# Decoder layer on eight cores: the scan's state factor in its coefficients, the skip term on TensorE, one root pair per join, experts ahead of routing, and a new scheduler table

## The chip, the cores and the metric

The kernel runs on the eight cores of one Trainium2 chip. The metric is the device time of one execution, in microseconds, by the slowest core. Two cores share one of four batch entries and exchange nothing: each computes what it needs of the tokens before its own. The profile is taken of one execution, on every core.

## The reference

The input is x (4 x 1024 x 256) and a context of 154 rows per batch entry. Three parts follow each other, each with a residual, each on a normalised copy of the tokens:

```python
x = x + mamba(layernorm(x));  x = x + cross_attention(layernorm(x), ctx);  x = x + block(layernorm(x))
# mamba: u = rmsnorm(x, norm_w); x_in, z = split(u @ in_proj_w); x_in = silu(x_in)
#   a = sigmoid(x_in @ A_proj_w + b); B = x_in @ B_proj_w; C = x_in @ C_proj_w
#   h[t] = a[t] * a_base * h[t-1] + B[t] * x_in[t]      (512 channels, 16 states each)
#   y = (h . C + D * x_in) * silu(z);  out = x + y @ out_proj_w
# block: causal attention of 16 heads on a second layernorm, then the mixture of experts:
#   h2 = layernorm(a); logits = h2 @ Wr + br; the best two of 8 experts, softmax over them: w
#   mid = gelu(h2 @ e_w1 + e_b1);  eo = mid @ e_w2 + e_b2;  out = sum_e w_e * eo_e + a
```

All eight experts are computed for every token and weighted by w, which is zero but for two. A layernorm of a layernorm (or an rmsnorm of one) needs two reciprocal square roots: of v + 1e-5, and of the variance that the first norm leaves, v / (v + 1e-5), plus the second's epsilon.

## The kernel before

**Two programs.** Even cores run the program `EARLIER`: they scan three quarters (of 256 tokens) and own the queries of tiles 0 to 4 (128 tokens each), in two halves of three and two tiles. Odd cores run `LATER`: they scan four quarters and own tiles 5 to 7. So an even core has more of the mixture, an odd one more of scan and attention. Names in the profile begin with early_ and late_.

**The plan.** The order of all work is written out before the kernel is built. `Plan` runs a small model of the four engines (`Clock`), with costs from the tables `WORK_US`, `PE_US` and `OUT_US`, and weaves generators: the scan's quarters (`early`, `latter`, `scan`), the attention's streams (reads, joins, rows, first and second pass, ends) and, with the lowest rank, `mixture`. Every engine, and SP, which issues the DMAs, then goes through the items of the plan that concern it in that one order. An item waits on semaphores for its inputs and its PSUM banks. So the tables change no instruction, but their order and which bank each uses.

**A quarter of the scan.** TensorE computes x_in, z, B, C and the decay. VectorE builds products of decays within chunks of eight tokens (`m_decay`, four stages): F (growing from the chunk's middle), zx (the inverse, times x_in), and per chunk kappa (from its start to its middle), F7 (from its middle to its end) and P7, their product. `m_fold` makes F*z and (D*x_in)*z. Then come `m_rep` (B and C laid out for the states), `m_zT` (zx transposed) and `m_G`, and for two groups of 256 channels: `m_U` (TensorE's product times F7 is laid into V), `m_W` (GpSimd: P7 times the state's power), `m_scan` (VectorE's scan over 32 chunks, V <- W*V + V), `m_H` (VectorE: the chunks' states times kappa, into J), `m_J` (J transposed by TensorE, copied to JT by ScalarE), `m_y` (products of JT, of zx transposed and Gm; VectorE multiplies them by F and adds (D*x_in)*z). `m_out` projects the quarter. V and zx have one buffer, so `m_U` waits until J is made, and `m_decay` until zx of the quarter before is transposed.

**Joins.** `join_cross`, `join_self` and `join_mixture` take a half of the tokens from one part to the next. A root is `rsqrt` on GpSimd, a power of -0.5. A self join (and the scan's head) has two: `s_start` with the first root, `s_norm1` (VectorE forms the variance after the first norm, GpSimd the second root), `s_norm2` (VectorE applies both), then `s_turn` on TensorE.

**Mixture.** `join_mixture` goes r_norm, r_turn, h2 (the tokens in two fp32r parts), logits, route, w_turn, store of the shares, e_bias; then the half counts as mixed. Only then may `up` steps (six products, gelu on ScalarE, two parts on VectorE) of this half start; `down` follows two steps behind, and at an expert's end `take_in` multiplies by the shares, which SP has read back from DRAM.

**Filling.** `share.fills` names places in the plan and a count of bf16 products that compute nothing there; they wait for the bank of the item behind them:

```python
def fill_idle(key):
    use = uses[key]
    wait_free(pe, use)
    for _ in range(share.fills[key]):
        nc.tensor.matmul(PS[:, use.bank, :], ident_bf[:], ident_bf[:, 0:1].to_broadcast([P, BANK]),
                         start=True, stop=True)
```

## Time and profile before

| | us |
|---|---|
| median of three runs | 636.63 (634.04 to 637.83) |
| profiled execution, whole | 633.24 |
| its span, slowest core (core 4) | 629.3 |
| spans of the even cores 0, 2, 4, 6 | 627.9, 629.1, 629.3, 627.5 |
| spans of the odd cores 1, 3, 5, 7 | 624.9, 619.8, 619.2, 622.9 |
| TensorE, VectorE, ScalarE, GpSimd busy on core 4 | 566.3, 413.0, 252.3, 174.6 |

The span runs from the first to the last instruction of a core. Busy shares are means over stages with different limits: the stages of core 4 are the scan (to 162 us), attention (to about 386), attention beside the first experts (to 476) and experts alone. On core 1 they are the scan (to 206), attention (to 458), the join (to 483) and the experts.

### The profile page before, as it was taken

To read this page: it belongs to the slowest core of one execution; us is meant where nothing else is said; L and a number is where in the kernel's file an instruction comes from. 1 tells how busy PE (TensorE), PEld (TensorE's weight loads), DVE (VectorE), ACT (ScalarE), POOL (GpSimd) and SP (SyncE) were. 2 spreads that over 40 slices of the span, in tenths; PEclk is the share of its full clock that TensorE was granted. 3 is DMA by queue.
4 is the path that set the end of the run, shared out by engine and by line. 5 is a ranking of instruction groups with operands and counts; after the bars stand their busy time and mean duration, and the time that the engine had idled before them with its cause. 6 is when DMAs were issued, how large, how long until landed. Compare 5 with 4: busy or idle time off the path is not lost.

```text
span 629.3 us, 9793 instructions; the slowest of 8 cores (619.2 to 629.3 us)
## 1 busy us (share of the span) xinstructions
PE 566.3 (90%) x3759; PEld 440.1 (70%) x3780; DVE 413.0 (66%) x873; ACT 252.3 (40%) x491; POOL 174.6 (28%) x148
## 2 busy tenths in 40 slices
PE   7999799989777898878887978998999999999997
PEld 2768578556432454554543645997999999999996
DVE  5796888778560657683857651686666665657654
ACT  2432132002037364117351557455544444444751
POOL 1452031113160001200000001463643333344880
PEclk9999999989957889999898887999999999999999
DMA  7302000000440120442022101333432324242650
GB/s 237 78 15 51 1 1 1 1 0 20 122 147 19 26 51 27 123 114 69 17 76 57 58 29 34 97 114 112 133 116 55 119 56 135 69 89 72 216 174 21
DMA packets 42530, 46.45 MB, mean 74 GB/s; under 512 B 8729, under 2 KB 32620, under 8 KB 42476
## 3 DMA queue, kind: packets, MB, share of 16 engines
q1 hardware_dynamic: 42479, 45.78, 25.3%
q8 instruction: 31, 0.51, 0.3%
q14 instruction: 20, 0.16, 0.1%
HBM read 41.90 MB, written 3.86 MB: 73 GB/s over the span
## 4 chain that ended last, share of the span: by engine, by line
PE 59%; DVE 20%; ACT 5%; issue 3%; POOL 1%; DMA 0%; DVEq 0%; POOLq 0%
PE early_PS L1740 18%; PE early_PS L1724 17%; DVE early_mx L2291 4%; PE early_PS L1632 3%; PE early_PS L1610 3%; PE early_PS L1757 3%; DVE early_oT L2320 2%; PE early_PS L1316 2%; PE early_PS L1478 2%; ACT early_qs L1885 2%; PE early_PS L1579 1%; PE early_PS L1463 1%; PE early_PS L1643 1%; DVE early_V L2204 1%; DVE early_J L2216 1%
## 5 line engine op out<-in xcount | busy, mean ns | idle before, releaser
L2593 POOL TENSOR_TENSOR early_w<-early_w_in,early_w 128x512 fp32r<-128x512 f32 x96 | 123.2, 1293 | 173.3 <-ACT early_w L1926 172.9
L1740 PE MATMUL early_PS<-early_mid,early_w 128*128 128x384 f32 (+1 forms) x768 | 129.4, 311 | 1.4 <-DVE early_mid L2472 1.4
L1724 PE MATMUL early_PS<-early_h,early_w 128*128 128x384 f32 (+1 forms) x768 | 128.9, 310 | 0.6 <-DVE early_totals L2489 0.6
L1740 PEld LDWEIGHTS early_PS<-early_mid,early_w 128*128 128x128 f32 x768 | 116.0, 191 | 2.3 <-DVE early_mid L2472 1.7
L1724 PEld LDWEIGHTS early_PS<-early_h,early_w 128*128 128x128 f32 x768 | 115.8, 189 | 2.2 <-issue 1.2
L2470 DVE CAST early_mid<-early_PS 128x384 fp32r<-128x384 f32 (+1 forms) x96 | 57.7, 601 | 88.4 <-ACT early_PS L1937 88.3
L1937 ACT ACTIVATE early_PS<-early_PS,early_eb 128x384 f32<-128x384 f32 (+1 forms) x128 | 61.5, 500 | 113.0 <-PE early_PS L1724 112.7
L2291 DVE TENSOR_REDUCE early_mx<-early_PS 128x2 f32<-128x308 f32 (+5 forms) x104 | 55.2, 581 | 35.3 <-PE early_PS L1579 20.0
L1757 PE MATMUL early_PS<-early_ident_bf 128*128 128x512 bf16 x220 | 58.6, 410 | 18.8 <-DVE early_mx L2291 11.1
L1897 ACT ACTIVATE early_pt<-early_PS 77x384 f32<-77x384 f32 (+5 forms) x136 | 57.5, 490 | 42.4 <-PE early_PS L1610 22.4
L1926 ACT CAST early_w<-early_w_in 128x512 fp32r<-128x512 f32 x96 | 58.5, 616 | 13.2 <-DMA early_w_in<-in_L_ffn_e_w 12.7
L2472 DVE TENSOR_TENSOR early_mid<-early_PS,early_mid 128x384 fp32r<-128x384 f32 (+1 forms) x96 | 57.8, 602 | 3.3
L1757 PEld LDWEIGHTS early_PS<-early_ident_bf 128*128 128x128 bf16 x241 | 23.9, 103 | 44.8 <-DVE early_mx L2291 11.4
L2521 POOL TENSOR_TENSOR early_sc<-early_sc,early_half 128x3 f32<-128x3 f32 (+1 forms) x8 | 6.6, 830 | 155.2 <-DVE early_sc L2396 71.9
L1610 PE MATMUL early_PS<-early_qs,early_keys 99*128 99x256 bf16 (+4 forms) x192 | 42.3, 311 | 6.4 <-ACT early_qs L1885 4.0
L1610 PEld LDWEIGHTS early_PS<-early_qs,early_keys 99*128 99x128 bf16 (+1 forms) x192 | 19.5, 113 | 26.1 <-issue 8.1
L1579 PE MATMUL early_PS<-early_keys,early_qs 96*128 96x154 bf16 (+3 forms) x208 | 34.1, 275 | 4.0 <-DVE early_mx L2291 2.6
L1579 PEld LDWEIGHTS early_PS<-early_keys,early_qs 96*128 96x128 bf16 x208 | 18.7, 107 | 19.9 <-issue 8.3
L1885 ACT CAST early_qs<-early_PS 3x768 bf16<-3x768 f32 (+1 forms) x24 | 20.1, 862 | 30.4 <-PE early_PS L1595 30.3
L2557 POOL TENSOR_TENSOR early_W<-early_P,early_w_mamba 128x512 f32<-128x512 f32 x12 | 16.0, 1356 | 30.9 <-DVE early_V L2204 30.9
L2320 DVE RECIPROCAL early_oT<-early_PS 128x384 f32<-128x384 f32 (+1 forms) x8 | 17.3, 2157 | 10.6 <-PE early_PS L1643 10.6
L1632 PE MATMUL early_PS<-early_pt,early_va_or_context 128*17 128x256 f32 (+5 forms) x256 | 20.5, 397 | 3.7 <-ACT early_pt L1897 3.6
(256 smaller groups left out, 744.1 us busy)
## 6 DMA issues: line engine op xcount, KB each, us to landing
early_w_in<-in_L_ffn_e_w SPq DMA_DIRECT2D x96, 256.0 KB, 3.2
early_shares<-early_w_store SPq DMA_DIRECT2D x8, 192.0 KB, 3.3
early_keys<-early_k_store SPq DMA_DIRECT2D x8, 144.0 KB, 2.8
early_keys<-early_k_store SPq DMA_DIRECT2D x12, 96.0 KB, 2.6
early_w_mamba<-in_L_attn_in_proj_w SPq DMA_DIRECT2D x1, 1024.0 KB, 6.5
early_w_mamba<-in_L_attn_A_proj_w SPq DMA_DIRECT2D x1, 1024.0 KB, 5.7
early_shares<-early_w_store SPq DMA_DIRECT2D x8, 128.0 KB, 4.1
early_qs<-early_xq_store SPq DMA_DIRECT2D x8, 96.0 KB, 2.6
```

Source lines behind the costliest of these rows:

```text
L1579: m = nc.tensor.matmul(banks(use)[:, base + c0:base + c1], queries(s, n, slice(0, ROWS))[:, j, t * P:(t + 1) * P], keys(s, n, j, c0, c1)[0 ...
L1610: m = nc.tensor.matmul(banks(use)[0:ksz, base + a:base + w], keys(s, n, j, k0, k0 + ksz)[0:STACKED], queries(s, n, slice(0, STACKED))[:, j ...
L1724: m = nc.tensor.matmul(banks(use)[:, i * w:(i + 1) * w], w1[:, load % 2, k, a, f * P:(f + 1) * P], h2[:, k, bb, c0:c0 + w], start=(k == 0 ...
L1740: m = nc.tensor.matmul(banks(use)[:, k * stride:k * stride + w], w2[:, load % W2S, f, a, k * P:(k + 1) * P], mid[:, n % (LAG + 1), bb, i * ...
L1757: nc.tensor.matmul(PS[:, use.bank, :], ident_bf[:], ident_bf[:, 0:1].to_broadcast([P, BANK]), start=True, stop=True)
L1897: nc.scalar.activation(pt[0:ksz, index % PTS, j0 % 2:j0 % 2 + per, a:w], banks(use)[0:ksz, 0:per * w].rearrange("p (j k) -> p j k", j=per) ...
L1926: nc.scalar.copy(piece_to(load, i, 0), piece_from(load, i)).then_inc(hi_made, 1)
L1937: m = nc.scalar.activation(part, part, ACT.Gelu, bias=eb1[:, e, f:f + 1])
L2291: nc.vector.tensor_reduce(mx[:, unit(s, n) % 2, t, j0:j0 + per], src, AX.X, ALU.max).then_inc(evicted["dve"], 1)
L2470: middle.step(nc.vector.tensor_copy(hi, gelu))
L2472: nc.vector.tensor_tensor(lo, gelu, hi.bitcast(F32), ALU.subtract).then_inc(evicted["dve"], 1)
L2593: nc.gpsimd.tensor_tensor(piece_to(load, i, 1), piece_from(load, i), piece_to(load, i, 0).bitcast(F32), ALU.subtract).then_inc(lo_made, 1)
```

## The change

- The scan's coefficients take the factor kappa in. V now holds the state times kappa of the next chunk: K7 = F7 times the next chunk's kappa (times 2^64, `LIFT`, which the tables for W and C take out again) stands for P7 in W and for F7 in U; the state carried to the next quarter is multiplied by kappa of its first chunk. So J is a mere copy of V in another layout, and `m_H` moves from VectorE to ScalarE. V has two buffers; J's layout is (h, k) instead of (k, h).
- The skip term D*x_in enters `m_y` as one more product, of diag(D) and zx (F undoes the inverse decay in zx); diag_D is made once by ScalarE. The product (D*x_in)*z and the addition after `m_y` go. zx has two buffers.
- `both_norms` forms both variances at once, v + 1e-5 and v*(1 + eps) + eps*1e-5; the power of the second is the product of both roots. One call of GpSimd has both. `m_norm1` and `s_norm1` go.
- `up` may be planned from the time that h2 is ready; only the share's read waits until the half is mixed.
- The three tables of costs are new. The filling tables go: while it plans, `stay_busy` puts filling where TensorE is idle for 0.9 us or more: between the scan's tables and the first products with the values into bank 7, without a wait; later only where the bank of the item was free before the gap began.
- m_xT and m_xs lie in memory that the keys and queries use later. ScalarE's eviction of `m_in` waits for zx, for the parts or for `m_A` and `m_bc`, no longer for the end of `m_y`.

```diff
+LIFT = 2.0 ** 64
+IDLE, SLACK, FILL = 0.9, 0.5, 0.225
-WORK_US = {... "xin_parts": 2.5, "m_xs": 1.1, "tables": 7.0, "m_decay": 4.0, "m_scan": 1.68, "m_H": 1.3, ...
+WORK_US = {... "xin_parts": 2.4, "m_xs": 0.8, "tables": 9.2, "m_decay": 2.6, "m_scan": 2.45, "m_H": 1.15, ...
-PE_US = {... "m_in": 6.12, "m_z": 1.7, "m_bc": 3.06, "m_A": 7.82, ... "m_y": 3.96, "m_out": 6.12, ... "up": 0.98, "down": 1.3, ...
+PE_US = {... "m_in": 3.6, "m_z": 3.1, "m_bc": 1.45, "m_A": 5.9, ... "m_y": 3.7, "m_out": 3.6, ... "up": 1.42, "down": 1.42, ...
+    def stay_busy(self, start, free, *key):
+        idle = start - self.pe_end
+        if self.spare and idle >= IDLE:
+            self.items.insert(-1, ("busy", int((idle - SLACK) / FILL), None))
+        elif self.warm and free <= self.pe_end - SLACK and idle >= IDLE:
+            self.items.insert(-1, ("busy", int((idle - SLACK) / FILL), key))
...
-            scaled.append(self.work("dve", WORK_US["m_H"], "m_H", q, p, after=done))
+            scaled.append(self.work("act", WORK_US["m_H"], "m_H", q, p, after=done))
...
-                yield 0.0, lambda: max(self.room(), 0.0 if self.done["mixture"] >= need else NEVER)
+                yield 0.0, lambda: max(self.room(), self.h2_ready.get(half, NEVER))
                 if n == share.starts[job + 1] - 1:
+                    yield 0.0, self.after_done(("mixture", half + 1))
                     self.add("share", job)
...
+                    m = nc.tensor.matmul(banks(use)[:, k * TQ:(k + 1) * TQ], diag_D[:, p * KP + k, :],
+                                         zx[:, q % 2, p * KP + k, :], start=False, stop=True, skip_group_check=True)
...
+            def both_norms(sc, moments, eps, made):
+                own.step(nc.vector.tensor_scalar(sc[:, 3], moments[:, :, 1], 1.0 + eps, eps * 1e-5, ALU.mult, ALU.add))
+                nc.vector.tensor_scalar(sc[:, 2], moments[:, :, 1], 1e-5, None, ALU.add).then_inc(made, 1)
...
-                nc.vector.tensor_tensor(flat(P7[:, s]), flat(kappa[:, s]), f7, ALU.mult).then_inc(p7_made, 1)
+                own.step(nc.vector.scalar_tensor_tensor(K7[:, s, :, 0:NC - 1], F7[:, s, :, 0:NC - 1], LIFT,
+                                                        kappa[:, s, :, 1:NC], ALU.mult, ALU.mult))
+                nc.vector.tensor_scalar(K7[:, s, :, NC - 1], F7[:, s, :, NC - 1], LIFT, None, ALU.mult).then_inc(k7_made, 1)
...
-                v = V33[:]
+                v = V33[:, I % 2]
                 own.settle()
-                dve.wait_ge(j_made, I)
+                if I >= 2:
+                    dve.wait_ge(j_made, I - 1)
...
+            def m_H(q, p):
+                I = group(q, p)
+                act.wait_ge(scanned, I + 1)
+                if I >= 1:
+                    wait_full("m_J", *group_at(I - 1))
+                nc.scalar.copy(J[:].rearrange("p h k (n c) -> p (k n) h c", n=N),
+                               V33[:, I % 2, :, 0:NC].rearrange("p s (h c) -> p s h c", c=CL)).then_inc(j_made, 1)
...
-                nc.vector.tensor_tensor(F, F, flat(xin2[:, q % 2, ks_, :]), ALU.add).then_inc(yz_made, 1)
```

## Rows read from the trace of the kernel before

**Rows 1.** Spans and granted clock of two cores

```profile
core 1: 624.9 us, clock 0.925
core 4: 629.3 us, clock 0.957
```

**Rows 2.** Core 4 by stages: window and length, then PE, PEld, DVE, ACT, POOL, PEclk

```profile
44.00:162.00 118.00, 107.07 (x638) 81.89 (x646) 92.05 (x162) 19.35 (x31) 25.59 (x22) 0.99 0.07 16
162.00:240.00 78.00, 62.72 (x392) 31.32 (x392) 42.32 (x103) 37.55 (x72) 13.19 (x12) 0.80 0.26 71
...
386.00:476.00 90.00, 87.92 (x520) 82.61 (x518) 58.08 (x113) 45.40 (x82) 44.22 (x35) 0.97 0.35 108
476.00:630.00 154.00, 149.59 (x1101) 148.52 (x1100) 93.48 (x166) 69.06 (x142) 67.25 (x53) 1.00 0.34 100
```

**Rows 3.** The same for core 1, the scan's stage

```profile
44.00:206.00 162.00, 143.39 (x907) 113.72 (x907) 141.07 (x253) 34.68 (x54) 41.96 (x32) 1.00 0.09 23
```

**Rows 4.** The chain that ended last, core 4, shares by line

```profile
by line: PE early_PS L1740 17.6%; PE early_PS L1724 17.2%; DVE early_mx L2291 4.1%; issue 3.3%; PE early_PS L1632 3.2%; PE early_PS L1610 3.0%; PE early_PS L1757 2.6%; DVE early_oT L2320 2.2%; PE early_PS L1316 1.8%; PE early_PS L1478 1.8%;
```

**Rows 5.** Core 4, 30 to 166 us, groups: count, busy us, mean ns, idle before

```profile
L2216 DVE TENSOR_TENSOR early_J<-early_V,early_kappa 128x512 f32<-128x512 f32 x12 | 12.0, 1041 | 0.1
L2166 DVE SCALAR_TENSOR_TENSOR early_xin<-early_xin,early_w_mamba,early_z 128x256 f32<-128x256 f32 x12 | 6.5, 602 | 0.1
L2233 DVE TENSOR_TENSOR early_F<-early_F,early_xin 128x512 f32<-128x512 f32 x6 | 4.5, 757 | 0.2
...
L1757 PE MATMUL early_PS<-early_ident_bf 128*128 128x512 bf16 x128 | 30.1, 379 | 2.0 <-DVE early_V L2192 1.4 <-issue 0.3
```

**Rows 6.** Timeline of core 4, third quarter: start, us, engine, line, operation

```profile
130.00 1.67 DVE L2166 SCALAR_TENSOR_TENSOR early_xin<-early_xin,early_w_mamba,early_z 128x256 f32<-128x256 f32 x4
...
138.50 2.36 DVE L2204 TENSOR_TENSOR_SCAN early_V<-early_W,early_V 128x1056 f32<-128x1056 f32 x1
...
140.89 2.14 DVE L2216 TENSOR_TENSOR early_J<-early_V,early_kappa 128x512 f32<-128x512 f32 x2
140.93 3.01 POOL L2557 TENSOR_TENSOR early_W<-early_P,early_w_mamba 128x512 f32<-128x512 f32 x2 [12.89 <-DVE early_V L2204]
...
146.10 2.35 DVE L2204 TENSOR_TENSOR_SCAN early_V<-early_W,early_V 128x1056 f32<-128x1056 f32 x1
...
157.42 3.73 PE L1478 MATMUL early_PS<-early_w_mamba,early_F 128*128 128x256 f32 x16 [0.17 <-DVE early_F L2233]
```

**Rows 7.** Groups of ScalarE on core 4

```profile
L1809 ACT CAST early_xin_parts<-early_xin 128x1024 fp32r<-128x1024 f32 x2 | 2.1, 1050 | 0.1
```

**Rows 8.** Timelines, roots: a self join of core 1, and one on core 4

```profile
322.68 1.01 POOL L2521 TENSOR_TENSOR late_sc<-late_sc,late_half 128x4 f32<-128x4 f32 x1 [40.09 <-DVE late_sc L2355]
...
324.37 1.01 POOL L2521 TENSOR_TENSOR late_sc<-late_sc,late_half 128x4 f32<-128x4 f32 x1 [0.68 <-DVE late_sc L2361]
...
163.23 0.70 POOL L2521 TENSOR_TENSOR early_sc<-early_sc,early_half 128x2 f32<-128x2 f32 x1 [6.41 <-DVE early_sc L2261]
```

**Rows 9.** Timelines: the mixture's join on core 1, and e_bias on core 4

```profile
473.22 1.03 DVE L2416 TENSOR_TENSOR late_h<-late_xT,late_h 128x384 fp32r<-128x384 f32 x2 [0.58 <-ACT late_h L1914]
...
482.43 5.37 PE L1724 MATMUL late_PS<-late_h,late_w 128*128 128x384 f32 x18
...
358.95 1.56 PE L1697 MATMUL early_PS<-early_bcs_BG_CG 8*128 8x256 f32 x6
```

**Rows 10.** Timeline of core 4, filling products; in brackets PE's idle time before

```profile
182.10 6.62 PE L1757 MATMUL early_PS<-early_ident_bf 128*128 128x512 bf16 x21 [3.77 <-DVE early_mx L2291]
...
340.68 3.92 PE L1757 MATMUL early_PS<-early_ident_bf 128*128 128x512 bf16 x12 [3.93 <-DVE early_mx L2291]
...
366.79 3.50 PE L1757 MATMUL early_PS<-early_ident_bf 128*128 128x512 bf16 x8 [2.85 <-ACT early_pt L1897]
```

**Rows 11.** Timeline of core 4, ScalarE: a table load and the gelu behind it

```profile
362.11 1.28 ACT L1937 ACT_TABLE_LOAD   x1
363.40 0.56 ACT L1937 ACTIVATE early_PS<-early_PS,early_eb 128x384 f32<-128x384 f32 x1
```

More of the change, by code:

```diff
@@ L203, with __init__ @@
 class Share:
-    def __init__(self, name, quarters, tiles, own, order, joins, solo, fills):
-        self.fills = fills
+    def __init__(self, name, quarters, tiles, own, order, joins, solo):
         self.name, self.quarters, self.tiles, self.solo = name, quarters, tiles, solo
@@ L219, in __init__ @@
         self.joins = [("CSM".index(at[0]), int(at[1])) for at in joins.split()]
-        self.norms = {join: sum(2 if s == SELF else 1 for s, _ in self.joins[:i]) for i, join in enumerate(self.joins)}
         self.split_order = [(CROSS, 0, 0)] + [
@@ L540, in scan @@
         yield 2.5, turned
[L541 to L542 removed]
+        done = yield from self.through("dve", "m_y", q, KI // KP - 1)
         yield 2, done
@@ L1474, in m_out @@
                 wait_free(pe, use)
-                pe.wait_ge(yz_made, group(q, KI // KP - 1) + 1)
+                for p in range(KI // KP):
+                    wait_evicted(pe, "m_y", q, p)
                 for t in range(QTT):
```

255 lines of the change are left out of this document (109 added, 146 removed).

## The prediction

> **What bounds the kernel now.** I read the spans first [rows 1]: the even cores, which own five tiles of queries, end last (core 4: 629.3 us); the odd ones, which own three and scan a quarter more, end 4 to 10 us earlier. So two paths have to be followed, and the even one sets the time. Then the busy times by stage. On core 4 [rows 2] the scan stage (44 to 162 us) has DVE busy 92.05 of 118 us and PE 107.07; near 30 of these are filling products that compute nothing (30.1 from 30 to 166 us [rows 5]); the last stage (476 us on) is PE alone, 149.59 busy in 153.3. So time saved anywhere before 386 us arrives at the end unchanged, and nothing after 476 us gets shorter. On core 1 [rows 3] the scan stage has DVE busy 141.07 of 162 us: there DVE is the bound. Third the chain that ended last [rows 4]: after the experts' products (L1740, L1724) come the row maxima (L2291, 4.1%) and the filling products of L1757, 2.6% or 16 us of the way to the end, which is strange for work that should only cover idle time.
>
> **Scan: the state factor and the skip term.** Removed from DVE are the twelve products J<-V,kappa, the twelve (D*x)*z and the six additions F+xin: 12.0 + 6.5 + 4.5 = 23.0 us on core 4 [rows 5], and by the same rows 30.7 on core 1, which scans four quarters instead of three. Added are one product of 128x124 and one of 128x4 per quarter for K7 instead of P7, and a product instead of the carry's copy; from the small rows around them I estimate 0.5 us a quarter. Net: 21.5 us less on core 4, 28.7 on core 1. What of it is on the path I read from the third quarter of core 4 [rows 6]. Scan to scan it is 138.50 to 146.10 = 7.6 us: scan 2.36, J 2.14, and then the carry's copy, the next V and a copy that belongs to another part. With two V buffers and J made by ScalarE, only POOL's W stands between: 2.36 + 3.01 + 0.1 = 5.5, so 2.1 less, three times 6.3. The (D*x)*z (1.67) stands right ahead of the m_rep products at 131.6 and PE waits for these: 1.7 in this quarter; in the other two PE was in other products at that point, so half of it: 3.4 together. The next quarter's decay work, which shares DVE, moves up by the last group's J and addition, 2 x 1.04 + 0.76 us by their means, but is held up by its own waits; I take half, 1.5, twice: 3. Against it: the skip term costs PE two more products of 256 columns per group. The m_out row has eight such (two instructions each) in 3.73 us, 0.47 each, so 0.93 a group; in the last group of each quarter it is on the path and replaces an addition of 0.76: +0.2, three times 0.6. Sum 6.3 + 3.4 + 3 - 0.6 = 12 us. Bounds: 4 us, if the order written out by the plan puts other PE work where the gain falls (one pair of scans and one fold), and 21.5, all of DVE's saving.
> J on ScalarE is not in the trace in this form. The nearest rows are its cast of 128x1024 from SBUF at 1.05 us [rows 7]; J has short runs, and I bound it by 1.0 and 2.1 (two of those) and take 1.1. ScalarE is busy 19.35 of 118 us there [rows 2]; behind J wait the copies JT and zT. At 2.1 the last group of a quarter would be 0.9 late, 2.7 in all. The four products that make diag_D (128x128 each, an eighth of that cast; an estimate of 0.3 us each) lie ahead of the first decay on ScalarE, behind the weights' casts: nothing. V double-buffered costs nothing. The skip-term product reads zx, now held for two quarters, and frees DVE from the wait for the last quarter's transposes: counted in the 3.
> Core 1 has a quarter more and DVE nearly full, so I take more than half of 28.7: 16 us, bounds 6 and 28.
>
> **One root pair.** In a self join DVE, POOL and DVE again stand in a row [rows 8]: the first root starts at 322.68, the second at 324.37, so a round is 1.7 us and one of the two goes, but the one root call has twice the elements: 0.70 us for two and 1.01 for four columns, so 0.16 each, +0.6. Net 1.1 per join, for a join that is waited for. In the scan's head the round lies beside the first loads; no row here tells which ends last, so I bound it by 0 and 1.7 and take 0, as PE has its weights to wait for. One join counts on core 4 (1.1), two on core 1 (2.2).
>
> **Experts ahead of routing.** On core 1 h is complete at 474.25 and the first up starts at 482.43 [rows 9]; between are logits, softmax, w_turn and e_bias, and fillings. The ups could start near 474.3; PE then still has about 1 us of logits, and e_bias 1.56 us (by core 4's row) and w_turn some 0.8 wherever they come. 8.2 - 1 - 2.4 = 4.8, say 5 us. On core 4 the second half's routing lies beside full PE (87.92 of 90 us [rows 2]): nothing; the first half's ups fill gaps 10 us earlier, but the same work is only moved into gaps while attention runs: 0.5. The share rows are stored after w_turn as before and are wanted only at the accumulator's end, eight steps later; the expert pieces behind them on SP's queue are wanted sooner, but their first load is in by then. Nothing.
>
> **The table and the filling.** This is the largest unknown, as every order changes. What can be read is the filling. Now it has counts for named places and waits for the bank of the work behind it; where that bank is the last to come, the filling starts exactly when the work could, and delays it. Three of these stand whole in the chain of waits too [rows 10]: 6.62, 3.92 and 3.50 us, 14.0 together. The 21 before the neg rows begin when the last row maximum frees the bank, 3.77 us after PE went idle: the whole 6.62 us are lost. The new rule places none where the bank comes late, and else fills from the start of the gap. It will misplace others, as it goes by planned idle time; one takes 0.38 us in its group's row. I take half of 14.0 back, 7 us; bounds 16 saved and 10 lost. On core 1 the chain has fewer of them: 3 us. For the order itself I take 0, since the new costs lie nearer to the rows than the old (m_out 3.6 for 3.73 us measured [rows 6], before 6.12), but what order they give I can't see.
>
> **Sum.** Core 4: 12 + 1.1 + 0.5 + 7 = 20.6, so a span of 608.7. Core 1: 16 + 2.2 + 5 + 3 = 26, so 599: the even cores still decide. The profiled execution took 633.24 us (629.3 and 3.9 around it); less 20.6 it is 612.6. The median of the runs is 3.4 higher, 636.63, which would make 616. I say 614.
>
> **The rivals.**
> (a) The freed DVE time stays unused. PE's order is written out, and between the scans it is full of the next quarter's products; DVE's idle time on core 4 was 26 of 118 us already. Then the scan gives 4, the fillings 3, the joins 1: 8 us, 628. For it: PE 107.07 of 118. Against: near 30 of these are fillings.
> (b) More than I count: the orders by the measured costs close the gaps too. Scan 21.5, fillings 14, joins 1.1, 3 more in attention (the clock was 0.80 from 162 to 240 us [rows 2]): 40 us, 596.
> (c) Slower: exponentials and gelus alternate on ScalarE. Ups that may start before the routing fall into core 4's second half of attention, whose exponentials go on past the first gelu. Each change of function loads a table, 1.28 us [rows 11]; a gelu between exponentials costs two, 2.57 us, and holds up the exponentials that PE waits for. If sixteen steps, those of two experts, came each between two exponentials, where a few do now, 13 more pairs would be 33 us on that path: -20.6 + 33 = +12, 645. It decides from eight pairs on (8 x 2.57 = 20.6). Against it: the mixture comes last in the order of streams, and its start moves by the routing's length only.
> The Trainium skill ("ScalarE: Activation LUTs", section "What ACT_TABLE_LOAD costs") gives about 2.66 us per switch, with a drain of 1.38 besides the load. By that rule four pairs would eat the gain. The trace doesn't agree: the load at 362.11 takes 1.28 us and its gelu starts at 363.40.
> (d) The change doesn't do what it says: J on ScalarE stalls V. With two buffers V waits for the J of two groups before, 5 us earlier; I give it no chance of its own.
>
> **Chances.** Forecast 0.60 (its own range 605 to 623), (a) 0.15, (b) 0.17, (c) and a bad order of any other kind 0.08. A measurement of this kernel can tell about 0.5%, 3.2 us, from no change. Faster by more: 0.60 + 0.17 + 0.11 of (a) = 0.88; within 0.5%: 0.05; slower 0.07. The range of 596 to 632 leaves out half of (b), part of (a) and (c), under 0.2. It also takes in the bounds of the fillings (10 lost gives 630) and of the scan (4 instead of 12 gives 622).
>
> **What would show it.** Right: scan to scan 5.5 us or less in a pair; J on ScalarE near 1.1 us; the third quarter's m_out on core 4 near 149 us instead of 157; DVE below 75 us in core 4's scan stage; no filling over 3 us in the chain; the first up on core 1 within 2 us of the logits; the last stage on core 4 as long as before. Wrong: even cores ahead of the odd ones; more than eight pairs of table loads while core 4's attention runs; filling products above 4% of the chain.

## The result: slower by 2.1%, and the odd cores decide

The changed kernel takes 649.48 us in the median of three executions (648.98 to 650.80), against 637.05 us before: ratio 1.021, 95% interval 1.018 to 1.025. A fourth execution, 687.88 us with the cores of both dies at a lower granted clock, is not counted. The forecast was 614 us, with a chance of 0.07 for slower. The spans by core show where it went:

```profile
core 0: 627.9 us, clock 0.929
core 1: 644.8 us, clock 0.931
...
core 4: 628.0 us, clock 0.935
core 5: 648.1 us, clock 0.922
```

This is the changed kernel. The even cores are where they were [rows 1], 630.8 us in the mean of four (628.5 before). The odd cores went from 621.7 to 644.6 in the mean and now end last. This is the first of the forecast's own signs against it, "even cores ahead of the odd ones".

Yet several steps of the change do by themselves what was forecast. Core 1 and core 4 after, the same windows as [rows 2, 3] (window, length, PE, PEld, DVE, ACT, POOL busy, granted clock, DMA share, GB/s):

```profile
44.00:206.00 162.00, 149.74 (x903) 117.96 (x902) 109.02 (x201) 40.78 (x58) 38.34 (x32) 0.98 0.09 23
```

```profile
44.00:162.00 118.00, 113.32 (x661) 88.13 (x670) 72.05 (x140) 25.43 (x37) 24.54 (x25) 0.97 0.07 16
162.00:240.00 78.00, 62.40 (x390) 31.82 (x390) 45.99 (x108) 39.18 (x74) 11.88 (x10) 0.76 0.24 70
...
476.00:630.00 154.00, 148.68 (x1095) 147.37 (x1095) 92.81 (x165) 68.61 (x141) 66.66 (x52) 1.00 0.34 98
```

DVE lost 20 us of work on core 4 (92.05 to 72.05) and 32 on core 1 (141.07 to 109.02). But PE took on 6 us in each, and has little room left: 113.32 of 118 and 149.74 of 162. The third quarter's pair on core 4, to set beside [rows 6]:

```profile
134.42 2.36 DVE L2212 TENSOR_TENSOR_SCAN early_V<-early_W,early_V 128x1056 f32<-128x1056 f32 x1
136.81 1.04 ACT L1862 COPY early_J<-early_V 128x1024 f32<-128x1024 f32 x1 [6.90 <-DVE early_V L2212]
136.86 2.07 POOL L2544 TENSOR_TENSOR early_W<-early_K,early_w_mamba 128x512 f32<-128x512 f32 x2 [5.46 <-DVE early_V L2212]
...
139.64 2.35 DVE L2212 TENSOR_TENSOR_SCAN early_V<-early_W,early_V 128x1056 f32<-128x1056 f32 x1
...
151.60 3.63 PE L1477 MATMUL early_PS<-early_w_mamba,early_F 128*128 128x256 f32 x16
```

Scan to scan is 5.2 us instead of 7.6, J on ScalarE takes 1.04 us (I took 1.1), GpSimd's W takes 2.07 us where it took 3.01 beside VectorE's J, and this quarter's m_out starts at 151.60 instead of 157.42. The pairs of the other two quarters gave less than that in this kernel: 7.1 and 7.1 us on core 4, against 9.3 and 7.2 before. Now the odd cores. Core 5 before, and after: the last two scans, and the first table load for exp, which marks the start of the attention's second pass:

```profile
186.28 2.36 DVE L2204 TENSOR_TENSOR_SCAN late_V<-late_W,late_V 128x1056 f32<-128x1056 f32 x1
193.13 2.36 DVE L2204 TENSOR_TENSOR_SCAN late_V<-late_W,late_V 128x1056 f32<-128x1056 f32 x1
...
210.15 1.28 ACT L1897 ACT_TABLE_LOAD   x1
```

```profile
195.62 2.36 DVE L2212 TENSOR_TENSOR_SCAN late_V<-late_W,late_V 128x1056 f32<-128x1056 f32 x1
200.22 2.36 DVE L2212 TENSOR_TENSOR_SCAN late_V<-late_W,late_V 128x1056 f32<-128x1056 f32 x1
...
237.05 1.28 ACT L1916 ACT_TABLE_LOAD   x1
```

The last scan is 7 us late, but the first exp 27 us. From there on nothing is made good: core 5 ends 29 us later. The steps from which the first exp follows are late on core 5 too. VectorE writes the normalised tokens of the first half late, and TensorE turns them at 163.90 instead of 149.58:

```profile
161.12 1.38 DVE L2058 TENSOR_SCALAR late_tokens<-late_X,late_mv,late_sc 128x256 f32<-128x256 f32 x4
163.90 1.04 PE L1486 MATMUL late_PS<-late_ident,late_tokens 128*128 128x128 f32 x8
```

The 110 us of core 5 that begin with the first exp, before and after:

```profile
210.00:320.00 110.00, 97.47 (x557) 46.03 (x558) 73.98 (x161) 61.44 (x108) 18.66 (x16) 0.94 0.21 59
```

```profile
237.00:347.00 110.00, 93.96 (x477) 42.11 (x477) 59.27 (x111) 57.71 (x105) 13.55 (x11) 0.81 0.20 59
```

The granted clock is 0.81 instead of 0.94 there. DVE is busy 15 us less, some 5 of them row maxima that it made ahead of the first exp here. 27 of the 29 us are there when the first exp starts. Core 5's chain of waits now has the row maxima at 7.2% (6.3% before) and the fillings at 3.5% (line numbers are those of the changed kernel):

```profile
by line: PE late_PS L1739 10.0%; PE late_PS L1723 9.9%; DVE late_mx L2283 7.2%; PE late_PS L1631 5.9%; PE late_PS L1609 3.8%; PE late_PS L1760 3.5%; issue 2.1%; PE late_PS L1311 2.1%; DVE late_oT L2312 2.0%; PE late_PS L1578 1.9%; PE late_P
```

### The profile page after: what moved, and what is told of

It reads as the page before. It is cut to its first block, busy times and chain, and to the rows that moved or that the text cites. A ratio compares the mean times of both kernels' runs of the same rounds, so it can differ in the third digit from the quotient of the medians.

```text
span 648.1 us, 8528 instructions; the slowest of 8 cores (627.9 to 648.1 us)
## 1 busy us (share of the span) xinstructions
PE 580.7 (90%) x3273; PEld 393.3 (61%) x3273; DVE 388.7 (60%) x768; ACT 247.0 (38%) x470; POOL 138.9 (21%) x113
## 4 chain that ended last, share of the span: by engine, by line
PE 53%; DVE 20%; ACT 4%; issue 2%; DMA 1%; POOL 1%; SPq 1%; DVEq 0%
PE late_PS L1739 10%; PE late_PS L1723 10%; DVE late_mx L2283 7%; PE late_PS L1631 6%; PE late_PS L1609 4%; PE late_PS L1760 4%; PE late_PS L1311 2%; DVE late_oT L2312 2%; PE late_PS L1578 2%; PE late_PS L1642 2%; PE late_PS L1477 2%; ACT late_pt L1916 1%; PE late_PS L1664 1%; PE late_PS L1594 1%; PE late_PS L1432 1%
## 5 line engine op out<-in xcount | busy, mean ns | idle before, releaser
L2283 DVE TENSOR_REDUCE late_mx<-late_PS 128x2 f32<-128x308 f32 (+3 forms) x112 | 75.3, 731 | 54.0 <-PE late_PS L1578 27.7
L2577 POOL TENSOR_TENSOR late_w<-late_w_in,late_w 128x512 fp32r<-128x512 f32 x64 | 82.2, 1286 | 96.9 <-ACT late_w L1945 96.9
L1916 ACT ACTIVATE late_pt<-late_PS 128x384 f32<-128x384 f32 (+3 forms) x192 | 81.0, 521 | 45.4 <-PE late_PS L1609 31.3
L1723 PE MATMUL late_PS<-late_h,late_w 128*128 128x384 f32 x384 | 78.5, 340 | 0.0
L1739 PE MATMUL late_PS<-late_mid,late_w 128*128 128x384 f32 x384 | 77.0, 335 | 0.0
L1723 PEld LDWEIGHTS late_PS<-late_h,late_w 128*128 128x128 f32 x384 | 68.9, 192 | 0.6 <-issue 0.6
L1739 PEld LDWEIGHTS late_PS<-late_mid,late_w 128*128 128x128 f32 x384 | 67.0, 188 | 0.9 <-DVE late_mid L2457 0.2
L1578 PE MATMUL late_PS<-late_keys,late_qs 96*128 96x154 bf16 (+1 forms) x224 | 48.8, 328 | 13.0 <-DVE late_mx L2283 9.3
L1609 PE MATMUL late_PS<-late_qs,late_keys 99*128 99x384 bf16 (+3 forms) x192 | 55.7, 378 | 5.3 <-ACT late_qs L1904 1.5
L1904 ACT CAST late_qs<-late_PS 3x1024 bf16<-3x1024 f32 (+1 forms) x24 | 21.7, 932 | 62.7 <-PE late_PS L1594 62.5
L1760 PE MATMUL late_PS<-late_ident_bf 128*128 128x512 bf16 x165 | 39.4, 385 | 0.0
L1755 PE MATMUL late_PS<-late_ident_bf 128*128 128x512 bf16 x135 | 34.5, 389 | 0.0
```

The source lines that it names most:

```text
L1578: m = nc.tensor.matmul(banks(use)[:, base + c0:base + c1], queries(s, n, slice(0, ROWS))[:, j, t * P:(t + 1) * P], keys(s, n, j, c0, c1)[0 ...
L1609: m = nc.tensor.matmul(banks(use)[0:ksz, base + a:base + w], keys(s, n, j, k0, k0 + ksz)[0:STACKED], queries(s, n, slice(0, STACKED))[:, j ...
L1723: m = nc.tensor.matmul(banks(use)[:, i * w:(i + 1) * w], w1[:, load % 2, k, a, f * P:(f + 1) * P], h2[:, k, bb, c0:c0 + w], start=(k == 0 ...
L1739: m = nc.tensor.matmul(banks(use)[:, k * stride:k * stride + w], w2[:, load % W2S, f, a, k * P:(k + 1) * P], mid[:, n % (LAG + 1), bb, i * ...
L1760: nc.tensor.matmul(PS[:, uses[key].bank, :], ident_bf[:], ident_bf[:, 0:1].to_broadcast([P, BANK]), start=True, stop=True)
L1916: nc.scalar.activation(pt[0:ksz, index % PTS, j0 % 2:j0 % 2 + per, a:w], banks(use)[0:ksz, 0:per * w].rearrange("p (j k) -> p j k", j=per) ...
```

## The experiments

Theories: **O**, the order that the new costs lay out is the loss and the structure gains; **S**, the structure itself loses (copies on ScalarE, skip products on TensorE); **F**, the new filling rule loses. All spans below are means over four cores, even and odd, in the one profiled execution; the ratios are of all counted executions, to the kernel before. Over all of them the means by core differ from these by up to 3 us (e5: 625.0 and 620.1, before: 631.0 and 622.0), so a difference of 2 us in a span shows nothing by itself.

| kernel | even | odd | ratio (95%) |
|---|---|---|---|
| before | 628.5 | 621.7 | 1 |
| changed | 630.8 | 644.6 | 1.021 (1.018 to 1.025) |
| e1 before, new costs | 659.1 | 671.2 | 1.061 (1.058 to 1.064) |
| e2 changed, no fillings | 636.7 | 660.4 | 1.046 (1.041 to 1.050) |
| e3 changed, A2 behind U | 626.5 | 642.2 | 1.019 (1.012 to 1.025) |
| e4 e3, and C1 later | 624.0 | 645.2 | 1.017 (1.011 to 1.022) |
| e5 structure, order of before | 626.3 | 617.8 | 0.990 (0.988 to 0.991) |
| e6 e5, experts ahead | 616.6 | 615.8 | 0.978 (0.977 to 0.979) |
| e7 before, new costs and filling | 639.9 | 660.9 | 1.041 (1.039 to 1.042) |
| e8 e6, new plan behind Mamba | 621.9 | 612.5 | 0.990 (0.986 to 0.994) |
| e9 e6, new plan in Mamba | 627.9 | 653.7 | 1.037 (1.034 to 1.040) |
| e10 e6, no Mamba fillings | 618.2 | 622.4 | 0.991 (0.988 to 0.995) |
| e11 e6, A2 before G1 | 629.7 | 630.8 | 1.001 (0.999 to 1.003) |
| e12 e6, turning late | 617.0 | 644.1 | 1.021 (1.017 to 1.025) |
| e13 e6, exp late | 619.3 | 633.6 | 1.004 (1.001 to 1.007) |
| e14 even e6, odd e8 | 617.6 | 609.0 | 0.982 (0.979 to 0.985) |
| e15 e14, three fillings out | 609.0 | 611.1 | 0.972 (0.969 to 0.975) |
| e16 e14, a filling in a spare bank | 613.7 | 611.2 | 0.975 (0.972 to 0.978) |

**Whole tables and whole rules.** e1 puts the new numbers of the three cost tables into the kernel before:

```diff
-PE_US = {... "m_in": 6.12, "m_z": 1.7, "m_A": 7.82, "m_out": 6.12, ...}
+PE_US = {... "m_in": 3.6, "m_z": 3.1, "m_A": 5.9, "m_out": 3.6, ...}
...
```

> The kernel before with only the planner's three cost tables replaced by the new ones (its two roots are kept, each with a cost of its own, and its fillings stay hung on their steps by name). Theory O (the order laid out by the new costs lost the time, the new structure gains): the odd cores, 619 to 625 in the trace of before, go to 640 to 655, the even ones stay within 628 to 636, so 648 to 660 by the clock of the whole run, ratio 1.02 to 1.035, and the scan of quarter 1 begins 43 to 46 us behind that of quarter 0 (38.9 before). Theory S (the new structure itself lost it: copies on ScalarE, skip products on TensorE): ratio 0.995 to 1.005. Theory F (the new filling rule lost it): also 0.995 to 1.005.

The loss comes, but far outside all that O had expected: 6.1% (expected 2 to 3.5), the even cores at 659.1 too, and on core 5 the scan of quarter 1 begins 49.3 us behind that of quarter 0. It is the largest loss of all runs, with the old structure and the old fillings, so neither S nor F is needed for a loss of this size. A part of it is the fillings, which hang on steps that now stand elsewhere; e7 will take that part out. e2 takes the fillings out of the changed kernel:

```diff
-            self.warm = self.spare = True
+            self.warm = self.spare = False
```

> The changed kernel with no filling products at all (163 on an even core and 300 on an odd one, by the plan, left out; order unchanged). Theory F (fillings overrun their idle time and push TensorE's queue): the odd cores come down from 641 to 648 to 620 to 630, ratio to before 0.985 to 1.0. Theory O: the odd cores keep their order and lose the fillings' warmth as well, 645 to 660, ratio 1.02 to 1.04. Theory S: as theory O.

F falls: it gets slower, 1.046, a little more than O had expected, and core 5's granted clock from 210 to 320 us is 0.73 instead of 0.80. e3 and e4 undo two placements that I had read from the traces:

```diff
+        if q == 2:
+            yield 0.0, lambda: 0.0 if ("m_U", 1, KI // KP - 1) in self.uses else NEVER
         if q >= A_FIRST and BC_FIRST:
...
             if s == CROSS:
+                yield 0.0, self.after_done(("rows", 1))
                 yield from self.join_cross(h)
```

The first edit is e3, both are e4.

> The changed kernel with one constraint in its planner: the products m_A of quarter 2 may not be laid out before the second m_U of quarter 1, as they stand in the kernel before. Theory O: quarter 1's scan begins 5 us earlier on every core, of which the odd cores keep 3 to 5 at the end (638 to 645 against 641 to 648), ratio to before 1.012 to 1.02; the largest part of the loss, at the start of attention, stays. Theory F: as before the edit, ratio 1.02, since 24 fillings instead of 26 stand around it. Theory S: 1.02.

> As e3, and the join of the second half of the cross attention (its norm, its turning and its split) may not begin before the row maxima of the first block are laid out, so that the first exp does not wait for it. Theory O: the first table load for exp on an odd core comes 10 to 17 us earlier than in the changed kernel (237.0), the odd cores end at 625 to 637, ratio 0.99 to 1.01. Theory F and theory S: 1.015 to 1.02, as e3.

The ratio of e3, 1.019, lies in the range of O, but its interval holds the 1.02 of the others, so it decides nothing. The scan of quarter 1 came 6.4 us earlier on core 4, but only 1.7 on core 5. e4 missed: 1.017 is what F and S had said, not O. The even cores gained 4 and 7 us; the odd ones, which decide, 2.4 us and nothing. The first exp of core 5 in e4 came at 230.0, 7 us earlier where 10 to 17 were expected, and the gain of the odd cores was gone again by the end. The turning of the first half's tokens stayed late (162.80 on core 5).

**Four corners.** e5 turns the question round. It has the changed kernel's instructions in exactly the order of before, with the same fillings (the planner of before, which keeps the costs of the dropped steps in its sums but issues nothing for them; the lines stand against the planner of before):

```diff
-        done = self.work("dve", WORK_US["m_norm1"], "m_norm1", 0)
+        done = self.clock.run("dve", WORK_US["m_norm1"])
...
-        self.work("dve", 1.2, "m_fold", q, 0, after=done)
+        self.clock.run("dve", 1.2, done)
...
+        if key in self.share.fills:
+            self.items.insert(-1, ("busy", self.share.fills[key], key))
```

> The changed kernel's instructions laid out exactly as the kernel before lays out its own: the planner and its costs are those of before, the fillings hang on the same steps in the same counts, the experts' products come after routing. New are the state factor in the scan's coefficients, the copy J on ScalarE, the skip term on TensorE and the one root pair. Theory O (the order lost the time, the structure gains as forecast): even cores 610 to 618, odd cores 600 to 612, ratio to before 0.97 to 0.985. Theory S (the structure loses too): even cores 628 to 640, ratio 1.0 to 1.02. A middle result, ratio 0.985 to 1.0, says that the order was the loss and that the forecast of the structure's gain was too large.

> As e5, with the experts' first products allowed ahead of routing, as in the changed kernel. Mamba and attention lie as in e5. Both theories expect what the forecast gave: an odd core 4 to 6 us shorter than in e5 and an even core 0 to 1 us, so a ratio to before equal to e5's or lower by 0.002 to 0.008, by whichever half decides in e5. If two more table loads for gelu per even core cost more than they save, the even cores are 2 to 3 us longer than in e5.

> The kernel before with the new costs and the new filling rule together (the 218 and 344 fillings that the rule lays), its own structure kept and the experts after routing. With e5 this makes four corners. If order and structure add, its ratio is that of the changed kernel (1.021) less the structure's part as e5 shows it: by theory O, e5 at 0.97 to 0.985, it is 1.035 to 1.055. The kernel of e1 (new costs, fillings hung on the old steps) had 1.061; where the old fillings standing at wrong steps were a part of that, this run is lower by it. Theory S: 1.0 to 1.02.

The structure gives 1.05%, the experts ahead 1.16% more (e6, over the 0.8 that was expected at most), the new plan costs 4.05% on the old structure (e7). The three add to +1.8%; the changed kernel has +2.1%. So the parts add within the intervals, S falls, and e6 beats both kernels. The gain of e5 is the middle case that its expectation named: the order was the loss, and the structure's gain was forecast too large. e7 is 2 points better than e1: with the new costs, the new filling rule is worth that much over fillings that hang on steps which now stand elsewhere.

**Where in the order.** e8 and e9 switch cost tables and filling rule at the last m_out:

```diff
+HEAD, REST = "old", "new"        # e8; in e9 "new", "old"
...
+SWITCH = lambda share: ("m_out", share.quarters - 1)
...
+        if key == SWITCH(self.share):
+            self.costs = REST
+            set_costs(REST)
```

> The kernel of e6, laid out by the costs and step-hung fillings of before up to the last m_out of a half, and from there (attention and experts) by the new costs and the new filling rule. If the loss of the order sits in the attention (first blocks of maxima run ahead, the join of the second half ahead of the first exp), most of the 4.3% between e6 (0.978) and the changed kernel (1.021) is back: ratio 1.0 to 1.015, odd cores 635 to 645, even cores 616 to 622. If it sits in Mamba: 0.978 to 0.985.

> The reverse of e8: new costs and new filling rule up to the last m_out, then the costs and step-hung fillings of before. If the loss sits in Mamba, ratio 1.0 to 1.02, with the last scan of an odd core 8 to 12 us behind that of e6 (190.5 on core 5). If it sits in the attention: 0.98 to 0.99. If the two losses add, e8 and e9 together stand 0.04 over twice e6's ratio.

Behind Mamba the new plan costs 1.2%, between the two expectations, and that on even cores; odd cores are 3 us better with it. Inside Mamba it costs 5.9% against e6, 38 us on the odd cores, more than either theory expected, though their last scan is only 12 us late (202.8 against 190.5 on core 5, about as expected). The two do not add: 1.2 and 5.9 make 7.1, and the changed kernel is 4.3% over e6, so a plan of one kind all through is better than e9's change from new to old. Still, on odd cores the loss is laid in Mamba's stage and paid behind it. The steps of other streams that are laid out between Mamba's are what is left. One of them is the turning (x_turn) of the first half's tokens, from which the queries of the cross attention are made. e11, e12 and e13 each put one placement of the changed kernel into e6:

```diff
+        if q == 1:                                            # e11, ahead of m_G
+            yield 0.0, lambda: 0.0 if ("m_A", 2) in self.uses else NEVER
...
+        if h == 0 and self.share.quarters == 4:               # e12, ahead of x_turn
+            yield 0.0, lambda: 0.0 if ("m_y", 2, 0) in self.uses else NEVER
...
+                                   0.0 if u or self.share.quarters == 3 or    # e13, ahead of exp
+                                   ("x_turn", 1) in self.uses and self.done["rows"] >= 2 else NEVER
```

> The kernel of e6 with one placement of the changed kernel: m_A of quarter 2 (about 6 us of TensorE) is laid out before m_G and m_U of quarter 1. Theory A (this placement is a main loss): the first scan of quarter 1 comes 5 to 7 us later on every core (37 us behind that of quarter 0 in e6, 42 to 44 here), 0 to 3 of it come back in the next quarter, even cores 618 to 623, ratio 0.982 to 0.99. Theory B (it only trades one quarter's time for the next's): ratio 0.978 to 0.981.

> The kernel of e6; on odd cores the turning of the first half's tokens for the cross attention is laid out behind m_y of quarter 2's first pair instead of behind m_bc of quarter 3, about 6 us later. Even cores are as in e6 (615 to 618). Given that, the planner of before itself lays the second half's join and three blocks' maxima ahead of the first exp on odd cores. Theory A (this is the loss in the attention): the first table load for exp on core 5 at 225 to 242 against 208.5 in e6, odd cores 630 to 650, ratio 1.0 to 1.025. Theory B (the odd cores' loss comes from Mamba's own length): odd cores 618 to 624, ratio 0.978 to 0.985.

> The kernel of e6; on odd cores the first exp's products are laid out only behind the second half's join and the second block's maxima, Mamba and the queries' turning as in e6. Even cores as in e6. If the order of the first attention steps is itself the loss: first exp on core 5 at 222 to 235, odd cores 628 to 645, ratio 1.0 to 1.02, near e12. If e12's loss comes from the queries' late arrival and not from this order: odd cores 612 to 622, ratio 0.976 to 0.983.

e12 shows a placement that is enough for the odd cores' loss. One constraint on one step, and the odd cores stand at 644.1 us (changed: 644.6), the ratio at 1.021, the number of the changed kernel. Core 5 in e6, then in e12:

```profile
151.05 1.03 PE L1499 MATMUL late_PS<-late_ident,late_tokens 128*128 128x128 f32 x8
...
166.81 4.06 SPq L2662 DMA_DIRECT2D late_xq_store<-late_parts  x2
...
190.28 0.30 PE L1591 MATMUL late_PS<-late_keys,late_qs 96*128 96x154 bf16 x2
...
208.54 1.28 ACT L1929 ACT_TABLE_LOAD   x1
```

```profile
159.52 1.04 PE L1501 MATMUL late_PS<-late_ident,late_tokens 128*128 128x128 f32 x8
...
179.26 0.91 SPq L2664 DMA_DIRECT2D late_xq_store<-late_parts  x2
...
205.58 1.25 PE L1593 MATMUL late_PS<-late_keys,late_qs 96*128 96x154 bf16 x12
...
232.47 1.28 ACT L1931 ACT_TABLE_LOAD   x1
```

Read it down the column: the turning 8.5 us late, the queries' store 12.5, the first products for row maxima 15.3, the first exp 23.9, the end of the core 26.7 (644.8 against 618.1); 1.8 us of each are there at the first scan already (68.91 against 67.12). My reading is that each step of the chain waits for its place in TensorE's written order besides its data. And the planner, seeing the queries late, laid the second half's join and three blocks' maxima ahead of the first exp. e13 has an order like that last part without the late queries: exp at 217.75, 9.2 us late, and the odd cores 18 us. That the other 10 us of e12 are the queries' own lateness is likely and not shown, since e13 lays out fewer maxima first.

Turning and first exp of core 5 in ten of the kernels, with the mean of the odd cores:

| kernel | turning | first exp | odd cores |
|---|---|---|---|
| before | 149.58 | 210.15 | 621.7 |
| e6 | 151.05 | 208.54 | 615.8 |
| e10 | 157.87 | 220.38 | 622.4 |
| e12 | 159.52 | 232.47 | 644.1 |
| e4 | 162.80 | 230.01 | 645.2 |
| e11 | 163.58 | 219.10 | 630.8 |
| changed | 163.90 | 237.05 | 644.6 |
| e9 | 166.99 | 241.63 | 653.7 |
| e7 | 170.80 | 246.33 | 660.9 |
| e1 | 175.39 | 261.28 | 671.2 |

The later the turning, the later the end, but for e10 and e11. There Mamba's own steps are late (last scan at 199.28 and 201.01, in e12 at 193.60), and the turning with them; the first exp follows by 62.5 and 55.5 us, in e12 by 73. This points to the place of the turning in the order, and what the planner then lays ahead of the first exp, and not to its hour alone. The changed kernel has some of both: its last scan is at 200.22, and the first exp comes 73 us behind the turning.

e11 cost more than its expectation (1.001 for at most 0.99). The planner moves more than the one step there: it also lays the first turning behind the second J, on even cores too. On core 4 the turning starts at 150.47 instead of 136.35, the first exp comes 13 us late (201.8 against 188.8), and the even cores stand at 629.7. The changed kernel's even cores, at 630.8, have another loss: there core 4 turns at 139.87, and the first exp comes at 187.49, earlier than in e6. m_A of quarter 2 costs the next scan what I read, 42.5 us behind that of quarter 0 instead of 37.3:

```profile
96.35 2.36 DVE L2225 TENSOR_TENSOR_SCAN early_V<-early_W,early_V 128x1056 f32<-128x1056 f32 x1
```

```profile
102.40 2.36 DVE L2227 TENSOR_TENSOR_SCAN early_V<-early_W,early_V 128x1056 f32<-128x1056 f32 x1
```

(e6 and e11, core 4). The third quarter takes 2 of these 6 us back (140.3 against 136.2), so of the 13 us some 4 are Mamba's, and the larger part is again the late start of the attention. What of it is m_A's alone was not taken apart.

**Fillings.** e10 leaves out those on Mamba's steps, e15 the three that stood whole in the chain of waits [rows 10], e16 moves the longest of them to a bank that nothing waits for. Both start from e14, which has e6's order on even cores and e8's on odd ones:

```diff
-        if key in self.share.fills:
+        if key in self.share.fills and key[0] not in MAMBA_STEPS:          # e10
...
-    ... ('neg_rows', 0, 0, 0): 21, ... ('r_turn', 0): 13, ('second', 1, 6, 1, 0): 9, ...     # e15, even cores
...
+            early = self.share.quarters == 3 and key == ("neg_rows", CROSS, 0, 0)             # e16
+            self.items.insert(-1, ("busy", self.share.fills[key], None if early else key))
```

> The kernel of e6 without the fillings that hang on Mamba's steps (115 of 241 on an even core, 88 of 250 on an odd one, about 0.225 us each). Why did the structure give the even cores' Mamba only 4 us of the forecast 12? Theory P (TensorE's queue, with the fillings' fixed counts in it, is the bound there, so the freed VectorE cannot be used): Mamba shortens by 6 to 12 us, ratio 0.962 to 0.975. Theory C (the fillings still cover true idle time and keep the clock): the granted clock in the scan stage falls from 1.00 to 0.85 or less, and Mamba gets longer by 3 to 10 us, ratio 0.98 to 0.995.

> Even cores with the instructions of e6, odd cores with those of e8 (new costs and filling rule from the end of Mamba). In e8 the odd cores took 606.9 to 615.7 and in e6 608.0 to 623.5; the even ones of e6 615.9 to 617.7. If the time is that of the slowest core and the cores do not disturb each other: spans 616 to 618 on even and 607 to 616 on odd cores, ratio 0.97 to 0.977, the shortest of all. If e8's longer even cores (617 to 628) came from the odd cores' program beside them: even cores 617 to 628, ratio 0.98 to 0.99.

> The kernel of e14 without, on the even cores, the three fillings that stood whole in the chain of waits before: the 21 ahead of the first neg rows, the 13 ahead of the mixture's turning and the 9 ahead of a later block's exponentials (6.0, 3.9 and 3.5 us in the traces). If the forecast's reading holds (they delay the work behind them and give little back), the even cores, 615 to 620 in e14, come down by 7 to 14 us to the odd cores' 607 to 612: ratio 0.962 to 0.972. If they buy the clock for the work behind them and cost nothing net: even cores 614 to 620, ratio 0.977 to 0.984. If they buy more than they cost: above 0.985, with a lower granted clock behind the places where they stood (from 180 to 215 us on core 4).

> The kernel of e14; the 21 products ahead of the first neg rows on even cores write into a bank that nothing else uses then, so they start when TensorE goes idle and not when the last row maximum has freed the bank of the neg rows. In e14 TensorE stood idle 3.31 us ahead of them and they took 6.02 us. If the place is all the loss: the neg rows come 3 us earlier and with them the whole core, even cores 612 to 617, ratio 0.974 to 0.98. If the work behind is set by something else: ratio as in e14, 0.979 to 0.985.

e10 falls on theory C's side (0.991), though the clock fell less than expected. Core 4's scan stage in e6 and in e10:

```profile
44.00:162.00 118.00, 114.29 (x688) 86.86 (x685) 75.03 (x142) 25.08 (x37) 25.71 (x25) 1.00 0.08 18
```

```profile
44.00:162.00 118.00, 95.90 (x566) 81.75 (x569) 73.22 (x139) 25.06 (x37) 23.61 (x22) 0.90 0.07 16
```

18 us of products that compute nothing go with a clock of 1.00 instead of 0.90. With them Mamba (first scan to the last m_out's addition) is 2 us shorter on core 4 and 8 on core 5 (139.0 against 146.8). So theory P falls in this form: without its fillings TensorE is idle for 22 of 118 us, and the stage is no shorter. The clock fell as well, so the run doesn't tell what the written order costs there and what the clock. e14 then shows that the time does not follow the odd cores where the even ones end later: the spans are as expected, odd 609.0 and even 617.6, and the ratio is 0.982, no better than e6, where 0.97 to 0.977 were expected. e15 has the shortest time of all, 620.8 us in its profiled execution, 2.8% under before; e16, at 2.5%, is within its interval. 180 to 215 us on core 4, e14 and e15:

```profile
180.00:215.00 35.00, 29.20 (x174) 13.11 (x175) 12.00 (x29) 19.23 (x38) 4.95 (x5) 0.79 0.08 20
```

```profile
180.00:215.00 35.00, 30.04 (x166) 13.84 (x165) 14.89 (x31) 20.85 (x43) 3.23 (x4) 0.70 0.07 20
```

Without the filling the clock behind it does fall, 0.79 to 0.70, and still DVE and ACT get more done in the same 35 us; the even cores end 8.6 us earlier. In e16 the same 21 products stay, but start when TensorE goes idle. Core 4 in e14, then in e16:

```profile
177.55 6.02 PE L1826 MATMUL early_PS<-early_ident_bf 128*128 128x512 bf16 x21 [3.31 <-DVE early_mx L2349]
```

```profile
176.49 4.74 PE L1816 MATMUL early_PS<-early_ident_bf 128*128 128x512 bf16 x21
181.16 0.83 PE L1655 MATMUL early_PS<-early_ident_bf,early_neg 128*3 128x128 bf16 x12
```

There is no idle time ahead of them any more, and the even cores gain 3.9 us by it.

## Why the prediction was wrong, by its own steps

**The step that failed** is "for the order itself I take 0", and with it "the even cores still decide". I reasoned that costs nearer to the measured rows can't lay out a worse order. e1 (+6.1%) and e7 (+4.1%) show that they do. The old costs were wrong by the rows (m_out 6.12 against 3.73 us), but they placed the turning of the first half early (core 5 in e6: 151.05). In the changed kernel it comes at 163.90, in e12 at 159.52, and what is laid out behind it lengthens the delay; e12 shows that such a placement on odd cores alone is enough for the whole 2.1%. That it is also the only one in the changed kernel is not shown: Mamba itself is longer there on odd cores, e4 undid two other placements and the turning stayed late, and no run moved the turning alone there. What costs the even cores of the changed kernel 14 us against e6 (630.8 and 616.6) stays open; their first exp is not late, and e8 shows some 5 of it in the plan behind Mamba. I had given "a bad order of any other kind" a share of 0.08 together with (c), and no price. It deserved bounds as wide as those of an unknown cost, which the sum did not carry.

**Scan, 12 us on core 4.** Mis-sized: Mamba from the first scan to the last m_out's addition got 4 us shorter in e5 and e6 (103.0 to 99.0). The pairs gave what was forecast and more (9.3, 7.2 and 7.6 us became 6.7, 4.9 and 4.7: 7.8 against 6.3). So of the pairs' gain half was lost again outside them, and nothing is left to see of the fold and decay terms, 3.4 + 3. Core 4 in the second quarter, before and in e6, where TensorE has no gap over 0.67 us from m_A to m_out and only six fillings:

```profile
97.13 6.09 PE L1324 MATMUL early_PS<-early_xin_parts,early_w_A_parts 128*128 128x256 f32 x48
...
115.16 3.73 PE L1478 MATMUL early_PS<-early_w_mamba,early_F 128*128 128x256 f32 x16 [0.64 <-DVE early_F L2233]
```

```profile
96.30 6.11 PE L1332 MATMUL early_PS<-early_xin_parts,early_w_A_parts 128*128 128x256 f32 x48
...
106.41 0.60 PE L1478 MATMUL early_PS<-early_zx,early_diag_D 128*128 128x256 f32 x2
...
115.44 3.70 PE L1490 MATMUL early_PS<-early_w_mamba,early_F 128*128 128x256 f32 x16
```

m_A to m_out's start takes 19.1 us instead of 18.0: the scans between are shorter, but J waits behind m_A in TensorE's order, as before, and four skip products of 0.60 us in rows (some 0.44 from start to start) are new. In this quarter that is rival (a), "PE's order is written out, and between the scans it is full", and its price for the scan (4 us) was what was measured. Whether it holds in the other two quarters, where the fillings stand, e10 leaves open. On the odd cores, for which I took more than half of DVE's saving, 16 us, the whole structure gave 3.9 (1.9 over all executions). I had called DVE the bound there at 141.07 of 162 us busy, and passed over PE in the same row: 143.39, fillings included.

**One root pair: right in its size.** Core 5, a self join before and in e5:

```profile
317.41 1.01 POOL L2521 TENSOR_TENSOR late_sc<-late_sc,late_half 128x4 f32<-128x4 f32 x1 [39.92 <-DVE late_sc L2355]
...
319.09 1.01 POOL L2521 TENSOR_TENSOR late_sc<-late_sc,late_half 128x4 f32<-128x4 f32 x1 [0.68 <-DVE late_sc L2361]
```

```profile
320.79 1.64 POOL L2522 TENSOR_TENSOR late_sc<-late_sc,late_half 128x8 f32<-128x8 f32 x1 [43.49 <-DVE late_sc L2065]
```

2.69 us from the first root's start to the last one's end became 1.64: 1.05, against 1.1. What of it reaches the end of a core was not measured alone.

**Experts ahead: 5 us on core 1 too large, 0.5 on core 4 far too small.** The wait went as forecast: in the changed kernel h is complete on core 5 at 501.50 and the first up starts at 502.52. But the odd cores of e6 are only 2.0 us shorter than those of e5, and core 5 has two more table loads of 1.28 us each. The even cores are 9.7 us shorter (7.8 over all executions), where e6's expectation still said 0 to 1. Their first up starts 8.5 us earlier (core 4: 353.93 against 362.38), near the ten that I took. I wrote that "the same work is only moved into gaps while attention runs". That is just what shortens a kernel whose last stage is TensorE alone: what is done in a gap is missing at the end. From 300 to 476 us TensorE is busy 164.9 us on core 4 in e6, 158.5 in e5. A part of this stretch, 360 to 400 us, e5 and e6:

```profile
360.00:400.00 40.00, 33.91 (x255) 22.27 (x254) 15.66 (x27) 25.34 (x42) 6.39 (x5) 0.91 0.18 55
```

```profile
360.00:400.00 40.00, 37.82 (x290) 28.65 (x288) 20.37 (x39) 26.18 (x45) 9.56 (x8) 0.96 0.16 47
```

**Fillings, 7 us on core 4: near, but not by the new rule.** e15 takes the three fillings away and gets 8.6 us, of the 12.8 that they take in the trace of e14 (6.0, 4.4 and 2.3). The new rule did not keep fillings out of the chain, as I had asked of it ("no filling over 3 us in the chain"): on core 5 of the changed kernel two stand there, 4.8 and 5.9 us. The longer one in the timeline:

```profile
370.84 6.04 PE L1760 MATMUL late_PS<-late_ident_bf 128*128 128x512 bf16 x27
```

What these two cost, and what the rule would give in the old order, was not measured.

**The rivals.** (c) did not decide by its own mechanism: core 4 of the changed kernel has 12 table loads instead of 10. Its 645 was also counted from the profiled execution; from the median of 636.63 it is 649. (d) fell: in e6 V waits for TensorE's products alone, never for J. The sum for core 4, a span of 608.7 us, is what e15 reaches, 609.0 in the mean of the even cores, by other shares (structure 2.2, experts 9.7, fillings 8.6, less 1.0 between e6 and e14). So the total agrees by luck: structure and joins were taken at 13.1 and experts at 0.5. The size of the gain was there; the changed kernel's order threw it away. e15's time, 620.8, stays above the 614; in its profiled execution one odd core takes 619.4 us, at a clock of 0.939.

## What to carry to other kernels

Where a planner writes the order, new costs are a change of their own: measure them with the old kernel, and the new kernel with the old order, before judging either. In the order, look first for the step from which the next stage's longest chain starts (here the turning that makes the queries), since one constraint there moved it by 8.5 us and the end by 26.7. And where the last stage is one engine at full load, its work that fits an earlier gap shortens the end (here 6.5 us more in the gaps of core 4, and even cores 7.8 to 9.7 us shorter).

## What the runs showed of the chip that I had not expected

A filling's worth lies in its place. In Mamba's stage 18 us of them on core 4 went with a granted clock of 1.00 instead of 0.90, and the stage was 2 us shorter with them. Three others, 12.8 us together in e14, stood whole in the chain; the first of them, between a row maximum and the products that waited for it, went with a clock of 0.79 instead of 0.70 in the 35 us around it, and without the three the even cores were 8.6 us shorter all the same. A second thing: GpSimd's two W products took 3.01 us while VectorE made J beside them (core 4 before, at 140.93), and 2.07 us in the changed kernel, where ScalarE makes J and VectorE does other work beside them (at 136.86).
